# An eight-core audio tower: the recurrent layer's transfers, three small layers and the group weights rearranged

### Which function is being tuned?

```python
def step(carry, xt):
    h, c = carry
    gates = xt @ Wi + h @ Wh + b
    i_, f_, g_, o_ = jnp.split(gates, 4, axis=-1)
    c = jax.nn.sigmoid(f_) * c + jax.nn.sigmoid(i_) * jnp.tanh(g_)
    h = jax.nn.sigmoid(o_) * jnp.tanh(c)
    return ((h, c), h @ Wo + bo)
```

### What was edited?

In the LSTM layer the masks are made from each token's two ranks, spread over the partitions by TensorE and compared with the expert's rank: on DVE for the first 4 steps, on GpSimd, inside the loop, for all others. The coefficients are spread by TensorE as well, inside the loop. The LSTM weights and the weights of the next four layers are loaded during the delta layer, into columns where that layer's `z` and `zq` have been read. Four of the eight products that prepare the input weights (`lessen`) now come before the transposes, the other four between the router and the spreads. The two picks of an expert are added before the output product. Linear and causal attention compute scores among 32 tokens in place of 128, the binned layer masks its input and accumulates over the experts in PSUM. `idle_products` are products with a result that is not read. Group weights are asked for one at a time: in the linear, binned, causal and compress blocks and in the head loop.

```diff
+IDLE = 256
+def idle_products(c, bank, moving, n):
+    for _ in range(n):
+        c.nc.tensor.matmul(bank[:, 0:IDLE], c.ident[:, :], moving[:, 0:IDLE], start=True, stop=True)
...
 def linear_attention
-            for group in range(W1_BUFS):
-                if group < G_BUFS:
-                    load_group(sp, c, A, group)
-                load_group_w1(sp, c, A, group)
+            load_group(sp, c, A, 0)
+            load_group_w1(sp, c, A, 0)
...
-                    ins = mm(psS[:, j, g * P:(g + 1) * P], QK[rows, LGROUPS + g, :], QK[rows, g, :],
-                             start=True, stop=True)
+                    for q in range(SPANS):
+                        ins = mm(psS[span(q), j, g * SPAN:(g + 1) * SPAN], QK[rows, LGROUPS + g, span(q)],
+                                 QK[rows, g, span(q)], start=True, stop=True)
...
 def binned_experts
-            o.after(v.tensor_reduce(total[:, :], picked[:, :, :].rearrange("p e d -> p d e"), AX, ALU.add))
-            v.tensor_tensor(c.T[:, 0, :], c.T[:, 0, :], total[:, :], ALU.add)
+            v.tensor_tensor(c.T[:, 0, :], c.T[:, 0, :], psO[:, 0:P], ALU.add)
...
+            for e in range(n_exp):
+                ins = mm(psE[:, e, :], K[:, e:e + 1].broadcast_to([P, P]), c.ident[:, :], start=True, stop=True)
...
+                ins = mm(psO[:, 0:P], picked[:, e, :], W[:, e * P:(e + 1) * P], start=e == 0, stop=e == n_exp - 1)
...
 def causal_attention
-            for h in range(CHEADS):
-                ins = a(pr[:, h, :], L[:, h, :], ACT.Exp, bias=top[:, h:h + 1], accum_out=total[:, h:h + 1])
+            a(pr[:, :, :], L[:, :, :], ACT.Exp, scale=float(CDIM) ** -0.5).then_inc(s["exp"], 1)
...
+            o.after(v.tensor_reduce(top[:, :], L[:, :, :], AX, ALU.max))
+            v.tensor_tensor(L[:, :, :], L[:, :, :], wide(top[:, :]), ALU.subtract).then_inc(s["sub"], 1)
+            dve.wait_ge(s["exp"], 1)
+            o.after(v.tensor_reduce(total[:, :], pr[:, :, :], AX, ALU.add))
+            o.after(v.reciprocal(inv[:, :], total[:, :]))
+            v.tensor_tensor(pr[:, :, :], pr[:, :, :], wide(inv[:, :]), ALU.mult).then_inc(s["pr"], 1)
+            dve.wait_ge(s["pr"], 1)
+            v.transpose(prT[:, :, :].rearrange("p h t -> p (h t)"), pr[:, :, :].rearrange("p h t -> p (h t)")
...
 def lstm_experts
-                sp.dma_start(maskB[:, :, lo:hi],
-                             mask_rows[:, lo:hi].unsqueeze(0).broadcast_to([P, TRACKS, hi - lo])
-                             ).then_inc(s["rest"], 16)
...
-            for i, name in enumerate(TAIL_COLS):
-                sp.wait_ge(h_row[0], TAIL_ISSUE + i * NEAR_STEPS)
-                sp.dma_start(c.tail[name][:, :], A[name]).then_inc(s["tail"], 16)
...
 gpsimd
+            for lo in range(NEAR_PAIRS * PAIR, TOKENS, UNIT):
+                pool.wait_ge(s["pickB"], 2 if lo + UNIT <= HALF else 3)
+                for e in range(MOE):
+                    ins = nc.gpsimd.tensor_scalar(maskB[:, e, :, lo:lo + UNIT], pickB[:, :, lo:lo + UNIT],
+                                                  float(MOE - e), None, ALU.is_equal)
+                ins.then_inc(s["far"], 1)
...
 vector
+            def near_masks(pair):
+                dve.wait_ge(s["pickB"], 1)
+                lo, hi = pair * PAIR, (pair + 1) * PAIR
+                v.tensor_tensor(maskB[:, :, :, lo:hi], chosen(pickB, lo, hi), ranks(PAIR), ALU.is_equal
+                                ).then_inc(s["near"], 1)
...
+            def sum_picks(lo, hi):
+                dve.wait_ge(s["hsel"], hi)
+                picks = hsel[:, :, lo:hi, :].rearrange("p (e k) r b -> p e k (r b)", k=PICKS)
+                v.tensor_tensor(hsum[:, :, lo:hi, :].rearrange("p e r b -> p e (r b)"), picks[:, :, 0], picks[:, :, 1],
+                                ALU.add).then_inc(s["hsum"], 1)
...
 tensor
+            lessen(0, 4)
+            transpose_tokens(c, pe, psC[:, 0:2, :].rearrange("p a n -> p (a n)"), X, s["x"], s["xps"])
...
+            lessen(4, 6)
+            pe.wait_ge(s["ident16"], 1)
+            spread_picks(0)
+            lessen(6, MOE)
+            spread_picks(1)
...
+            steps(pe, body, {4: own_coefficients, 7: spread_coefficients})
...
-            for q in range(TRACKS):
-                ins = mm(psG[:, 0, 0:P], hsel[:, q, :, :].rearrange("p r b -> p (r b)"),
-                         w("wo")[:, q // PICKS * P:(q // PICKS + 1) * P], start=False, stop=q == TRACKS - 1)
+            idle_products(c, psG[:, 1, :], w("wh"), 5)
+            pe.wait_ge(s["hsum"], 3)
+            for e in range(MOE):
+                ins = mm(psG[:, 0, 0:P], hsum[:, e, :, :].rearrange("p r b -> p (r b)"),
+                         w("wo")[:, e * P:(e + 1) * P], start=False, stop=e == MOE - 1)
...
 def delta_attention
+            lstm_cols = columns(LSTM_COLS)[1]
+            sp.wait_ge(s["gs"], DHEADS)
+            sp.wait_ge(s["zsum"], DHEADS)
+            sp.dma_start(c.late[:, 0:Z_COLS], A["lstm"][:, 0:Z_COLS]).then_inc(s_late, 16)
+            sp.wait_ge(s["sums"], 1)
+            sp.dma_start(c.late[:, Z_COLS:lstm_cols], A["lstm"][:, Z_COLS:]).then_inc(s_late, 16)
+            for name, (lo, hi) in late_columns().items():
+                sp.dma_start(c.late[:, lo:hi], A[name]).then_inc(s_late, 16)
+            sp.wait_ge(s_late, 16 * (2 + len(TAIL_COLS)))
```

More of the change, by code:

```diff
@@ L853, with span, span_order @@
 LINEAR_COLS = [("qkn", LINEAR_UNITS * P), ("qkn_b", LINEAR_UNITS), ("v", LGROUPS * P), ("v_b", LGROUPS * P),
-               ("mask", P), ("out", LGROUPS * P), ("out_b", P)]
-def row_mask(np):
+               ("mask", SPAN), ("out", LGROUPS * P), ("out_b", P)]
+def span(q):
+    return slice(q * SPAN, (q + 1) * SPAN)
+def span_order(np):
     t = np.arange(P)
-    return ((t[:, None] // PLACES == t[None, :] // PLACES) & (t[:, None] <= t[None, :])).astype(np.float32)
+    other = t[:, None] // SPAN * SPAN + np.arange(SPAN)
+    return t[:, None], other, t[:, None] // PLACES == other // PLACES
 def lay_linear(np, x, A):
@@ L950, in _ @@
             norm.apply(dve, X, c.T, s["x"])
+            dve.wait_ge(s["qkps"], 2)
+            for u in range(LGROUPS, 2 * LGROUPS):
+                v.tensor_scalar(QK[:, u, :], projected(u), w("qkn_b")[:, u:u + 1], None, ALU.add).then_inc(s["k"], 1)
             dve.wait_ge(s["vps"], 1)
@@ L1016, in binned_experts, with _ @@
         psK = c.ps("binned_psK", [P, HALF], st)
-        s = {k: c.sem("binned_" + k) for k in ("x", "xps", "xT", "out", "ones", "kbqps", "ord")}
+        psO = c.ps("binned_psO", [P, HALF], st)
+        s = {k: c.sem("binned_" + k) for k in ("x", "xps", "xT", "k", "spread", "picked", "out", "ones", "kbqps", "ord")}
         block = st.enter_context(nc.Block())
+        @block.sync
+        def _(sp):
+            load_group(sp, c, A, 1)
         @block.gpsimd
@@ L1050, in _ @@
-            o.after(ins)
-            o.after(v.tensor_reduce(total[:, :], picked[:, :, :].rearrange("p e d -> p d e"), AX, ALU.add))
-            v.tensor_tensor(c.T[:, 0, :], c.T[:, 0, :], total[:, :], ALU.add)
+                dve.wait_ge(s["spread"], half + 1)
+                v.tensor_tensor(picked[:, experts, :], psE[:, experts, :],
+                                XT[:, :].unsqueeze(1).broadcast_to([P, n_exp // 2, P]), ALU.mult
+                                ).then_inc(s["picked"], 1)
@@ L1054, in _ @@
+            dve.wait_ge(s["out"], 1)
+            v.tensor_tensor(c.T[:, 0, :], c.T[:, 0, :], psO[:, 0:P], ALU.add)
         @block.tensor
         def _(pe):
+            mm = nc.tensor.matmul
             bias_products(c, psK, False).then_inc(s["kbqps"], 1)
+            idle_products(c, psO, W, 3)
             pe.wait_ge(s["x"], 1)
             nc.tensor.transpose(psT[:, 0:P], X[:, 0, :], c.ident[:, :]).then_inc(s["xps"], 1)
[L1060 to L1064, removed]
+            pe.wait_ge(s["k"], 1)
@@ new lines, in _ @@
+            for e in range(n_exp):
+                ins = mm(psE[:, e, :], K[:, e:e + 1].broadcast_to([P, P]), c.ident[:, :], start=True, stop=True)
+                if e % (n_exp // 2) == n_exp // 2 - 1:
+                    ins.then_inc(s["spread"], 1)
+            for e in range(n_exp):
+                if e % (n_exp // 2) == 0:
+                    pe.wait_ge(s["picked"], e // (n_exp // 2) + 1)
+                ins = mm(psO[:, 0:P], picked[:, e, :], W[:, e * P:(e + 1) * P], start=e == 0, stop=e == n_exp - 1)
@@ L1075, in heads @@
         return np.transpose(a, (1, 0, 2)).reshape(P, CHEADS * CDIM)
+    own, other, same = span_order(np)
     A["causal"] = pack(np, CAUSAL_COLS, {
@@ L1078, in lay_causal @@
         "o": np.transpose(x["L3_attn_W_o"].reshape(CPAIRS, P, P), (1, 0, 2)).reshape(P, CPAIRS * P),
-        "mask": np.where(row_mask(np).T > 0, 0, MASKED).astype(np.float32)})
+        "mask": np.where(same & (other <= own), 0, MASKED).astype(np.float32)})
 def causal_attention(c, A):
@@ L1187, in _ @@
                     rows = slice(r * CDIM, (r + 1) * CDIM)
[L1188 to L1189 removed]
```

(54 more changed lines are left out.)

344 lines of the change are left out of this document (168 added, 176 removed).

### What did one profiled run look like?

How to read it: one execution, slowest core, us unless ns; L and a number is a source line. 1 busy time by engine, 2 the same in 40 slices (tenths; PEclk the granted TensorE clock), 3 DMA queues, 4 the chain that set the end, 5 groups by cost and what they waited for, 6 DMA issues and landing times. The chain is left out here.

```text
span 1070.3 us, 27851 instructions; the slowest of 8 cores (1049.8 to 1070.3 us)
## 1 busy us (share of the span) xinstructions
PE 817.7 (76%) x12111; PEld 588.8 (55%) x12111; DVE 714.7 (67%) x1582; ACT 425.5 (40%) x1062; POOL 115.6 (11%) x98
## 2 busy tenths in 40 slices
PE   4566547788794765938569889998997677999876
PEld 1111112323442455937449789988986456687654
DVE  4567665999584589977538868987885332445634
ACT  0000006862164653612135445554552134576544
POOL 0000010000002000000140000000000004674620
PEclk9899988799796888558769989999998568899978
DMA  9999920000102895000070211011000921235200
GB/s 274 322 342 343 341 93 0 0 0 1 48 1 73 213 229 162 1 2 4 0 245 5 66 60 39 25 46 58 5 5 8 337 113 47 91 130 205 80 1 2
DMA packets 17259, 107.39 MB, mean 100 GB/s; under 512 B 1985, under 2 KB 6513, under 8 KB 7281
## 3 DMA queue, kind: packets, MB, share of 16 engines
q1 hardware_dynamic: 17138, 105.62, 30.6%
HBM read 88.73 MB, written 0.11 MB: 83 GB/s over the span
## 5 line engine op out<-in xcount | busy, mean ns | idle before, releaser
L1601 PE MATMUL lstm_psG<-lstm_wi_less,lstm_xm 128*32 128x128 f32 x4096 | 147.6, 274 | 11.6 <-issue 10.9
L1612 PE MATMUL lstm_psG<-lstm_w,lstm_hT 128*32 128x128 f32 x4032 | 146.8, 277 | 6.1 <-issue 4.3
L1601 PEld LDWEIGHTS lstm_psG<-lstm_wi_less,lstm_xm 128*32 128x32 f32 x4096 | 122.9, 110 | 16.1 <-issue 14.3
L322 PE MATMUL emb_acc<-gene_ring 128*64 128x512 f32 x312 | 82.3, 655 | 63.3 <-DVE gene_ring L299 63.3
L299 DVE TENSOR_TENSOR gene_ring<-gene_ring 128x2048 f32<-128x2048 f32 x39 | 89.4, 2292 | 54.4 <-DMA gene_ring<-in_genes 54.3
L1612 PEld LDWEIGHTS lstm_psG<-lstm_w,lstm_hT 128*32 128x32 f32 x4032 | 114.3, 110 | 17.1 <-issue 7.2
L322 PEld LDWEIGHTS emb_acc<-gene_ring 128*64 128x64 f32 x312 | 20.5, 146 | 124.3 <-DVE gene_ring L299 98.2
L561 DVE TENSOR_TENSOR_SCAN mamba_state<-mamba_dA,mamba_du 128x1088 f32<-128x1088 f32 x32 | 74.3, 2399 | 0.1
L1420 ACT ACTIVATE lstm_cellt<-lstm_cell 128x128 f32<-128x128 f32 x128 | 39.7, 310 | 77.1 <-DVE lstm_cell L1522 77.1
L615 PE MATMUL mamba_psO<-mamba_state,mamba_wa 128*128 128x512 f32 x128 | 62.1, 612 | 9.6 <-DVE mamba_state L561 9.6
L1416 ACT ACTIVATE lstm_sig<-lstm_psG 128x256 f32<-128x256 f32 x128 | 49.2, 384 | 46.3 <-PE lstm_psG L1612 45.2
(11 more groups left out here) (466 smaller groups left out, 1526.1 us busy)
## 6 DMA issues: line engine op xcount, KB each, us to landing
gene_ring<-in_genes SPq DMA_DIRECT2D x39, 1120.0 KB, 16.7
group_w_ring<-in_g_w SPq DMA_DIRECT2D x8, 2048.0 KB, 11.5
delta_y_rolled<-delta_y SPq DMA_DIRECT2D x16, 896.0 KB, 5.5
group_ring<-in_g_qkv SPq DMA_DIRECT2D x8, 1224.5 KB, 8.8
lstm_w<-in_lstm SPq DMA_DIRECT2D x1, 2560.0 KB
lstm_w<-in_lstm SPq DMA_DIRECT2D x1, 2048.0 KB, 9.0
lstm_maskB<-lstm_mask_rows SPq DMA_DIRECT2D x1, 2048.0 KB, 12.9
lstm_maskB<-lstm_mask_rows SPq DMA_DIRECT2D x1, 1536.0 KB, 10.5
```

The source lines that it names most:

```text
L322: ins = nc.tensor.matmul(acc[half * ROWS:(half + 1) * ROWS, q * HALF:(q + 1) * HALF], rows[:, EMB + P:EMB_ROW], rows[:, lo:lo + HALF], sta ...
L1601: ins = mm(gate_rows(t % 2, g, j, chunk), rows, columns_of(WI, e, chunk), start=j == 0, stop=alone and j == MEMBERS - 1)
L1612: ins = mm(gate_rows(t % 2, g, j, chunk), rows, columns_of(w("wh"), e, chunk), start=False, stop=j == MEMBERS - 1)
```

### What were the times without the change?

| | us |
|---|---|
| time before, median of 3 (range) | 1073.16 (1070.86 to 1075.34) |
| the profiled execution, its own time | 1072.05 |
| its span on the slowest core, core 7 | 1070.3 |
| spans of the eight cores | 1049.8 to 1070.3 |
| PE busy / DVE busy / ACT busy | 817.7 / 714.7 / 425.5 |
| end of the delta layer | 531.6 |
| LSTM layer, of that its loop | 532.8 to 825.8, 561.2 to 817.6 |
| linear, binned, causal layer | 826.7 to 839.2, 839.5 to 850.5, 850.8 to 873.8 |

### What was expected?

The prediction took TensorE as the LSTM loop's limit while fed, slowed by large transfers. Its terms, 12 + 7 + 3.5 + 4 - 1 + 2 + 4 - 3 - 1.5 - 1, gave 26 us less: 1047 us, 8 times in 10 between 1032 and 1061.

### What happened to the run time?

The edit saved 3.5% of the run time.

The changed kernel takes 1035.08 us (median; 1034.44 to 1036.89) against 1072.87 us before: a ratio of 0.9649, 95% interval 0.9626 to 0.9673, or 37.8 us less. Forecast were 26 us less, 1047 us in a range of 1032 to 1061 us. The ratios leave out disturbed runs and the medians do not, and the kernel before was run again beside the experiments (medians of 1078.44 and 1076.6 us); so experiments are compared by their ratios and stages.

A forecast was written before the change was run, and what follows sets the result against it.

The forecast's parts named there:

- Transfers in the loop: LSTM loop: TensorE's pace falls beside large transfers; without them 12 us less, all on the path.
- Start of the layer: LSTM layer: with half the preparation ahead of the transposes and no mask transposes, the loop begins 7 us earlier after the logits.
- GpSimd's masks: LSTM loop: masks made on GpSimd beside a DVE busy 9.14 of 10 us cost 3 us.
- The rival: GpSimd's 120 mask operations slow DVE's by about a third, its stretch grows 30 us: 1079 us; chance of slower 0.04.
- Coefficients in the loop: LSTM loop: the coefficients, now in the loop, cost 1.5 us.
- Output product: Behind the LSTM loop: the product halves from 6.76 us, 3.5 us less, a little more at a higher clock.
- Causal layer: Masking to value products, 8.6 us: 4 us less; more small products, with the linear layer's, give 1 us back.
- Binned layer: Binned layer: it loses its reduction and gains a spread, 2 us less.
- Clock and group weights: Across the three layers: a warmer clock and group weights that no longer arrive together, 4 us less.
- Delta layer: Delta layer: the new transfers cost 1 us, falling into a stretch where little else is fetched.

The follow-up runs named there:

- a variant that kept them: Kernel after with three groups' qkv and four groups' W1 weights asked for at once at the linear layer's start: ratio 0.9669, 1041.82 us.
- the six variants: Six follow-up runs, each the kernel after with one thing changed; measured ratios against the kernel before from 0.9617 to 0.9763.

### Why was the prediction right in direction and too small?

The kernel became faster by 37.8 us (1072.87 to 1035.08 us), of which a mean core shows 32.6 us. That lies inside the forecast's range of 1032 to 1061 us, 11.8 us beyond its sum of 26. The main cause is that TensorE no longer stops or works at the low clock around the recurrent layer: 11.9 us at its start, 11.1 us in its loop. With the preparation of the input weights put back behind the router, the start took 26.6 us against 16.4 us (before: 28.3). With about 6 MB of transfers put back into the loop, it took 261.4 us against 249.5 us (before: 260.6). TensorE's stops in the loop (idle times of 0.5 us or more in which it waits for nothing) came to 14.8 us on a mean core before, 0.6 us after, and 9.7 us with these transfers back; they stand where a block of TensorE's instructions ends, every 127 matmul records. That the transfers hold up the next block is inferred. The third part, 8.4 us, is the causal layer, 6.7 of it by its smaller arithmetic.

- **Transfers in the loop, 12 us: about right, somewhat too small.** Put back they cost 11.9 us, without the 1 MB broadcast of the coefficients and with the 2 MB broadcast in packets of 16 KB, where the kernel before had 1 KB. The stops alone fell by 14.2 us. What was a mere dip of the pace in the forecast is a stop in the trace: on core 4 of before TensorE issues nothing for 10.27 us amid a group of products, while a broadcast holds 76.5 to 86.3% of the DMA engines, and then works at the lower clock.
- **Start of the layer, 7 us earlier after the logits: too small.** It was 10.2 us after the logits (16.6 to 6.4 us), and 11.9 us in the whole stage. The forecast counted half of the preparation as moved ahead. Nearly all of the eight products, 8.63 us when they stand together, leave the path, as the second half runs while VectorE ranks the experts; and the first four bring up the clock for the router, 3.55 to 1.91 us.
- **GpSimd's masks, 3 us given back: too large.** Without them the loop was 0.6 us shorter. The rival, DVE operations a third longer and 1079 us, does not occur: the one that changes most has a mean of 316 ns beside GpSimd and 292 ns without it.
- **Coefficients in the loop, 1.5 us: probably too small, and not isolated.** Their spread alone holds TensorE for 2.8 us on core 4, from 575.2 us on, with 32 records, and on three of the eight cores the granted clock then fell to 0.84 to 0.88. The loop's balance fits this: 14.2 us of stops less 0.6 for the masks and 2.8 for the spread are 10.8 us (an estimate), and 11.1 were measured. The forecast's net for the loop was 7.5 us.
- **Output product, 3.5 us: right,** 3.3 us in its stage.
- **Causal layer, 4 us less and 1 us back for its many small products: too small.** Put back wide, the arithmetic costs 6.7 us. From masking to values it gave 4.8 us, much as forecast; the 1 us has the wrong sign in this layer, since its 64 small records take 0.76 us where 16 wide ones took 1.16, and the values 1.05 us for 1.98.
- **Binned layer, 2 us: 1.2 us.** The spread's sixteen records took 3.28 us.
- **Clock and group weights, 4 us in the three layers: the step that can't be kept as put.** Without the unread products linear, binned and causal layer are 5.3 us longer together, but 3.7 us of that is a stop of TensorE in the linear layer and not clock. With all group weights asked for at once the causal layer is 2.6 us longer, 1.8 us of it a stop at the end of a block of instructions. Before to after, the linear layer won 0.2 us only.
- **Delta layer, 1 us given back: nothing seen.** 202.0 us before and after; with the four later loads taken out of it again it took 200.7 us, but 200.8 us in a variant that kept them.
- **Not foreseen: 4.6 us lost behind.** Without them the time would have been about 1030.5 us (an estimate), just under the range: that the time lies in it is in part luck. The heads took 141.8 us against 139.2 us. Windows in the heads, cores 3 and 4 of after:

```profile
core 3: us, PE busy (x) PEld busy (x) DVE busy (x) ACT busy (x) POOL busy (x), PEclk, DMA share, GB/s
...
890.00:930.00 40.00, 39.95 (x313) 31.60 (x303) 19.46 (x18) 24.91 (x41) 23.24 (x14) 0.89 0.39 138
930.00:960.00 30.00, 30.00 (x216) 24.15 (x215) 19.70 (x17) 18.43 (x32) 15.47 (x10) 0.87 0.39 153
...
core 4: us, PE busy (x) PEld busy (x) DVE busy (x) ACT busy (x) POOL busy (x), PEclk, DMA share, GB/s
...
882.00:920.00 38.00, 37.46 (x336) 29.55 (x336) 19.21 (x17) 24.77 (x41) 25.39 (x15) 1.00 0.37 136
920.00:950.00 30.00, 29.03 (x236) 22.60 (x226) 21.11 (x18) 18.31 (x32) 15.30 (x10) 1.00 0.42 166
```

  Core 3 works at a granted clock of 0.87 to 0.89 with TensorE never idle and takes 142.7 us, core 4 at 1.00 takes 139.3 us. From 890 to 960 us cores 0 to 3 all have 0.88 and take 142.5 to 143.5 us, cores 6 and 7 have 0.95 and take 141.9 us, cores 4 and 5 have 1.00 and take 139.3 us. Five of the six variants, whose heads do the same work, took 139.3 or 139.4 us, so the 2.6 us go with this execution's clock and not with the change. The 2.0 us that the compress stage lost (54.7 to 56.7 us) stay open; the variants have 55.4 to 56.5 us.
- **The slowest core.** The terms were read on core 7, the slowest of before. But its loop, 256.1 us, was the shortest of the eight; the others went up to 269.3 us. The longest stop stands at the same place of the stream on all cores, but lasts 4.0 us on one and 10.3 us on two others. After, the loops lie between 246.0 and 252.2 us. The time is that of the slowest core: it stood 7.9 us above the mean span before and 3.3 us after, and this makes 37.2 us in the spans out of a mean of 32.6.

### What carries over to other kernels?

An engine that is fed by a long unrolled stream of instructions can be stopped by a large transfer beside it, even one that nobody waits for: look for gaps "issue" inside a group of like products and at even distances in the stream, on all cores, and move such transfers to where the engine rests. It need not be: in the linear layer of the kernel after, with 70% of the DMA engines busy, TensorE did not stop. Work that prepares operands belongs in the engine's wait for statistics and routing, where it also brings up the clock for what follows. Read the loss on every core, not only on the slowest: it can differ by 13 us in one loop, and the worst core sets the time.

### What did the runs show of the hardware?

- Beside a broadcast of 2 MB in packets of 1 KB, which landed in 9.5 to 17.7 us, TensorE stopped for 4.0 to 10.3 us on the eight cores of before. Beside one of the same size in packets of 16 KB, which landed in 8.0 to 10.6 us, the longest stop was 1.9 to 4.1 us. The plain load of 1.4 MB of weights pulled the window behind it down to 259 records of 367 on core 7.
- TensorE's stops with nothing to wait for stood on a grid of 127 records, 254 instructions with the weight loads, in the loop of before on all eight cores. With the group weights asked for at once, beside transfers at 98.1% of the DMA engines, it stopped for 1.5 to 2.3 us at one of these places in the causal layer, where it did not stop without them.
- GpSimd compared 128 x 128 elements into bf16 in 575 ns, 120 times beside a DVE busy over 9 of 10 us, and the mean of the DVE addition that it slowed most was 316 ns against 292 ns.
- 64 records of 64 x 32 by 32 columns (32 float32 products) took 0.76 us together. 32 records of 4 rows by 128 columns (16 products), all on the same columns of the array, took 2.8 us at full clock.
- With TensorE never idle the granted clock came to 0.87 to 0.89 over 70 us of the heads on core 3, and was 1.00 on core 4 in the same execution.
